# x W0 of 24 groups by feature in 512 columns, a different place for it in the slot, and a reordered SyncE queue in a two-layer graph network

### Which function is being tuned?

```python
def _L0_gnn_ref(x, adj, weight, bias):              # first layer
    y = einsum('nm,bmd->bnd', adj, x)
    return einsum('bnd,do->bno', y, weight) + bias   # weight is W0

def _L1_gnn_ref(x, in_mat, out_mat, ...):            # second layer, in_mat = out_mat = adj
    h = x
    for _ in range(3):
        a = einsum('nm,bmd->bnd', adj, h)
        av = concatenate([a, a], axis=-1)
        z = sigmoid(lin(av, w3) + lin(h, u3))
        r = sigmoid(lin(av, w4) + lin(h, u3))
        hv = tanh(lin(av, w5) + lin(r * h, u5))
        h = (1 - z) * h + z * hv
    return h

x = layernorm(x + _L0_gnn_ref(x, adj, W0, b0))
x = layernorm(x + _L1_gnn_ref(x, adj, adj, ...))
# x: (128, 128, 256) = (batch, node, feature), adj: (128, 128), all float32
```

### Which lines change?

For groups 8 to 31, x W0 is computed with W0 as the stationary side and x as the moving side: twelve matmuls of 512 columns, whose result lies by feature. VectorE therefore transposes x by another pattern, and after the product transposes `ps_l` back in 32 by 32 blocks into `h0_blocks` (`product_blocks`, two instructions); SyncE writes that to the new `xw_scratch` and reads it back by quadrants into `h_t`, and ScalarE and VectorE split it from there rather than from PSUM. The product is issued one slot earlier and behind W4 rather than behind U3; the turn of x for groups above 8 is one slot earlier as well, while the graph matmuls of the product stay in their slot. The copy of x and the copy of the product on ScalarE (`turned_high`, `product_high`) stand at the end of their slots, behind `update_gate`. The sum on VectorE is two instructions. SyncE writes the new move behind the graph result, and reads the graph result and the new move ahead of the state, h0 and x. In the start, the bias row is spread by a matmul of 128 rows (ones by a matrix that is zero but for the bias in its first row) between the second and third batch of the first graph product.

```diff
@@ -55,16 +55,22 @@
     LATER = range(FOUR, GROUPS)
     WHOLE, HALVES = (slice(0, COLS),), (slice(0, COLS // 2), slice(COLS // 2, COLS))
     FIRST_PRODUCTS = {FOUR: 2, FOUR + 1: 4, FOUR + 2: 6}
-    TURN = {g: g - FOUR if g < FOUR + 2 else STEPS * g - 16 for g in LATER}
-    PRODUCT = {g: FIRST_PRODUCTS[g] if g in FIRST_PRODUCTS else STEPS * g - 12 for g in LATER}
-    SUM = {g: PRODUCT[g] + 1 for g in LATER}
-    MEASURE = {g: PRODUCT[g] + 2 for g in LATER}
-    NORM = {g: PRODUCT[g] + 3 for g in LATER}
+
+
+    BY_FEATURE = range(2 * FOUR, GROUPS)
+    TURN = {g: g - FOUR if g < FOUR + 2 else STEPS * g - 16 - (g > 2 * FOUR) for g in LATER}
+    READ = {g: STEPS * g - 15 if g in BY_FEATURE else TURN[g] + 1 for g in LATER}
+    PARTS = {g: FIRST_PRODUCTS[g] if g in FIRST_PRODUCTS else STEPS * g - 12 for g in LATER}
+    PRODUCT = {g: PARTS[g] - (g in BY_FEATURE) for g in LATER}
+    BACK = {g: PRODUCT[g] for g in BY_FEATURE}
+    SUM = {g: PARTS[g] + 1 for g in LATER}
+    MEASURE = {g: PARTS[g] + 2 for g in LATER}
+    NORM = {g: PARTS[g] + 3 for g in LATER}
     BLOCKS_AT = {g: 6 if g == FOUR else NORM[g] for g in LATER}
 
     def group_at(s, stage, behind=0):
 
-        for g in LATER:
+        for g in stage:
             if stage[g] + behind == s:
                 return g
         return None
...
@@ -178,9 +184,9 @@
         x_pass = x_total, x_neg_mean, sb("x_spread", [P, G])
         out_pass = sb("out_total", [P, G]), sb("out_neg_mean", [P, G]), sb("out_spread", [P, G])
         ident = sb("ident", [P, P])
-        bias_row, bias_one, ones = sb("bias_row", [P, D]), sb("bias_one", [1, D]), sb("ones", [1, P])
-
-        h0_scratch, x_scratch = scratch("h0_scratch"), scratch("x_scratch")
+        bias_row, bias_one, ones = sb("bias_row", [P, D]), sb("bias_one", [P, D]), sb("ones", [P, P])
+
+        h0_scratch, x_scratch, xw_scratch = scratch("h0_scratch"), scratch("x_scratch"), scratch("xw_scratch")
         h_scratch, a_scratch = some(2, scratch, "h_scratch"), some(2, scratch, "a_scratch")
 
         def bank_pair(name):
...
@@ -410,6 +418,18 @@
                     sp.wait_ge(h_blocks_ready, nth_move[g - H_RING, STEPS - 1] + 1)
                 to_quadrants(h_t[g % H_RING][:, :, :, :], x_scratch, x_moved)
 
+            def write_xw(g):
+                n = g - BY_FEATURE[0]
+                sp.wait_ge(xw_blocks_ready, n + 1)
+                if n >= 1:
+                    sp.wait_ge(xw_moved, n * MOVED)
+                to_dram(xw_scratch, h0_blocks[:, :, :], xw_written)
+
+            def read_xw(g):
+
+                sp.wait_ge(xw_written, (g - BY_FEATURE[0] + 1) * 16)
+                to_quadrants(h_t[g % H_RING][:, :, :, :], xw_scratch, xw_moved)
+
             def store_last():
 
                 sp.wait_ge(last_half, 1)
...
@@ -449,22 +469,26 @@
 
             for s in range(END + 1):
                 h0_next = group_at(s, BLOCKS_AT, 1) if s + 1 >= FOUR else s + 1
-                x_next = group_at(s, TURN, 1)
+                x_next, x_landing, xw_next = group_at(s, TURN, 1), group_at(s, READ), group_at(s, BACK, 1)
 
                 if FOUR <= s + 1 < SLOTS:
                     write_a(s + 1)
+                if xw_next is not None:
+                    write_xw(xw_next)
                 if h0_next is not None:
                     write_h0(h0_next)
                 if x_next is not None:
                     write_x(x_next)
+                if FOUR <= s + 1 < SLOTS:
+                    read_a(s + 1)
+                if xw_next is not None:
+                    read_xw(xw_next)
                 for g in output_at(s, 1):
                     read_h(nth_move[g, STEPS - 1])
-                if FOUR <= s + 1 < SLOTS:
-                    read_a(s + 1)
                 if h0_next is not None:
                     read_h0(h0_next)
-                if x_next is not None:
-                    read_x(x_next)
+                if x_landing is not None:
+                    read_x(x_landing)
                 if h0_next in first_state:
                     read_h0_again(h0_next)
                 for g in result_at(s, STORE, LAST_STORE):
...
@@ -546,6 +570,15 @@
 
                 pe.wait_ge(y_added, after(g - 1))
                 pe.wait_ge(xt_lo_ready, g - FOUR + 1)
+                if g in BY_FEATURE:
+                    for o in range(C):
+                        for n, (v, w) in enumerate(((ax_hi, w0_hi), (ax_hi, w0_lo), (ax_lo, w0_hi))):
+                            for c in range(C):
+                                mm = pe.matmul(ps_l[:, o, :], w[:, c, o * P:(o + 1) * P], v[:, c, :],
+                                               start=n == 0 and c == 0, stop=n == 2 and c == C - 1,
+                                               skip_group_check=True)
+                    mm.then_inc(xw_done, 1)
+                    return
                 hi, lo = by_batch_and_chunk(ax_hi), by_batch_and_chunk(ax_lo)
                 for b in range(G):
                     for c in range(C):
...
@@ -654,20 +687,26 @@
                 split_product(ps_h, "u5", rh_hi, rh_lo, False, True, h_done, rh_parts)
 
             def first_layer(s):
-                if (g := group_at(s, PRODUCT)) is not None:
+                if (g := group_at(s, PRODUCT)) is not None and g not in BY_FEATURE:
                     first_product(g)
                 if (g := group_at(s, SUM)) is not None:
                     graph_of_product(g)
 
+            def first_layer_by_feature(s):
+                if (g := group_at(s, PRODUCT)) in BY_FEATURE:
+                    first_product(g)
+
 
             pe.wait_ge(idle_ready, 1)
             for _ in range(8):
                 pe.matmul(ps_a[:, 0, 0:P], ident[:, :], ident[:, :], start=True, stop=True)
-            pe.wait_ge(bias_in_s, 16)
-            pe.wait_ge(ones_ready, 1)
-            pe.matmul(ps_l[:, 0, 0:D], ones[:, :], bias_one[:, :], start=True, stop=True).then_inc(bias_spread, 1)
             pe.wait_ge(adj_in, 16)
             for b in range(G):
+                if b == G // 2:
+
+                    pe.wait_ge(bias_in_s, 16)
+                    pe.wait_ge(ones_ready, 1)
+                    pe.matmul(ps_l[:, 0, 0:D], ones[:, :], bias_one[:, :], start=True, stop=True).then_inc(bias_spread, 1)
                 first_graph(0, range(b, b + 1))
             first_weights(0, range(G // 2))
             first_weights(0, range(G // 2, G))
...
@@ -694,6 +733,7 @@
                 state_product(s)
                 first_layer(s)
                 r_product(s)
+                first_layer_by_feature(s)
                 candidate_product(s)
                 gates(s)
 
...
@@ -729,10 +769,17 @@
             def turned_high(g):
                 act.wait_ge(y_done, after(g - 1))
                 act.wait_ge(x_moved, (g - FOUR + 1) * MOVED)
+                if g in BY_FEATURE:
+                    copy(in_quadrants(ax_hi), chunks_first(h_t[g % H_RING])).then_inc(xt_hi_ready, 1)
+                    return
                 copy(by_batch_and_chunk(ax_hi).rearrange("p r (j e) -> p j r e", e=Q),
                      h_t[g % H_RING][:, :, :, :].rearrange("p j c (b e) -> p j (c b) e", e=Q)).then_inc(xt_hi_ready, 1)
 
             def product_high(g):
+                if g in BY_FEATURE:
+                    act.wait_ge(xw_moved, (g - BY_FEATURE[0] + 1) * MOVED)
+                    copy(flat(ax_hi), flat_blocks(h_t[g % H_RING])).then_inc(xw_hi_ready, 1)
+                    return
                 act.wait_ge(xw_done, g - FOUR + 1)
                 copy(flat(ax_hi), flat(ps_l)).then_inc(xw_hi_ready, 1)
 
...
@@ -953,9 +1002,9 @@
                     node_high(s + 2)
                 if 3 <= s + 1 < SLOTS and s != 1:
                     state_high(s + 1)
-                if (g := group_at(s, PRODUCT, -1)) is not None and g > FOUR:
+                if (g := group_at(s, PRODUCT, -1)) is not None and g > FOUR and g not in BY_FEATURE:
                     turned_high(g)
-                if (g := group_at(s, PRODUCT)) is not None:
+                if (g := group_at(s, PRODUCT)) is not None and g not in BY_FEATURE:
                     product_high(g)
                 if s < SLOTS:
                     reset_gate(s)
...
@@ -973,6 +1022,10 @@
                     first_rows(ROWS.index(s))
                 if s < SLOTS - 1:
                     update_gate(s)
+                if (g := group_at(s, PRODUCT, -1)) in BY_FEATURE:
+                    turned_high(g)
+                if (g := group_at(s, PARTS)) in BY_FEATURE:
+                    product_high(g)
                 if (g := group_at(s, MEASURE)) is not None:
                     first_spreads(g)
                 for g in early_output_at(s, MEAN):
...
@@ -1048,12 +1101,23 @@
                     dve.wait_ge(x_written, (earlier[-1] - FOUR + 1) * 16)
                 if not turned_in_a_blocks(g):
                     dve.wait_ge(h0_written, 16 * (FOUR + len([k for k in LATER if BLOCKS_AT[k] < TURN[g]])))
```

(36 more changed lines are left out.)

### Where does the old version spend its time?

How to read it: one execution, slowest core, us unless ns; L and a number is a source line. 1 busy time by engine, 2 the same in 40 slices (tenths; PEclk the granted TensorE clock), 3 DMA queues, 4 the chain that set the end, 5 groups by cost and what they waited for, 6 DMA issues and landing times.

```text
span 1597.5 us, 21887 instructions
## 1 busy us (share of the span) xinstructions
PE 1584.8 (99%) x7402; PEld 1329.3 (83%) x7402; DVE 1393.4 (87%) x1426; ACT 1155.7 (72%) x2306; POOL 332.6 (21%) x391
## 2 busy tenths in 40 slices
PE   9999999999999999999999999999999999999997
PEld 8888888888888888888888888888888888888885
DVE  6888888889889898998989888898988898888888
ACT  4677677767777777776787777777777777776666
POOL 5111112123121221212212112212122121210023
PEclk9999999999999999999999999999999999999999
DMA  5555545765456654676636675466755567456444
GB/s 188 177 165 191 177 143 182 227 221 190 152 186 224 209 196 136 198 224 211 198 126 202 214 225 182 152 195 219 224 159 171 185 224 219 137 158 196 164 155 158
DMA packets 216209, 298.03 MB, mean 187 GB/s; under 512 B 21281, under 2 KB 184482, under 8 KB 216098
## 3 DMA queue, kind: packets, MB, share of 16 engines
q1 hardware_dynamic: 215680, 296.31, 58.0%
q10 hardware_dynamic: 418, 0.33, 0.1%
HBM read 150.28 MB, written 146.28 MB: 186 GB/s over the span
## 4 chain that ended last, share of the span: by engine, by line
PE 96%; ACT 1%; DVE 1%; SPq 1%; DMA 0%; issue 0%; POOL 0%; ACTq 0%; DVEq 0%; POOLq 0%
PE ps_r L496 48%; PE ps_h L496 32%; PE ps_al L596 8%; PE ps_al L553 5%; PE ps_al L563 2%; SPq L341 1%; PE ps_al L577 0%; PE ps_al L540 0%; DMA h_scratch_a<-h_blocks_a 0%; PE ps_h L520 0%; PE ps_al L665 0%; PE ps_al L520 0%; PE ps_h L540 0%; DMA h_landed_a<-h_scratch_a 0%; ACT result_b L809 0%
## 5 line engine op out<-in xcount | busy, mean ns | idle before, releaser
L1123 DVE STREAM_TRANSPOSE a_blocks<-ps_al 128x1024 f32<-128x1024 f32 x92 | 114.9, 1249 | 103.5 <-PE ps_al L596 103.4
L893 ACT ACTIVATE rh<-ps_r,bias_r 128x512 f32<-128x512 f32 x192 | 129.0, 684 | 87.2 <-PE ps_r L496 83.0
L711 ACT ACTIVATE rh_hi<-rh 128x512 fp32r<-128x512 f32 x192 | 119.0, 632 | 76.8 <-DVE rh L1151 76.4
L905 ACT ACTIVATE z_sb<-ps_r,bias_z 128x512 f32<-128x512 f32 x192 | 126.9, 681 | 42.3 <-PE ps_r L496 41.6
L1163 DVE TENSOR_TENSOR hv<-hv,z_sb 128x1024 f32<-128x1024 f32 x95 | 130.3, 1372 | 10.3 <-DVE hv L1160 0.5
L1001 DVE TENSOR_TENSOR rh_lo<-rh,rh_hi 128x512 fp32r<-128x512 f32 x192 | 125.9, 689 | 9.1
L909 ACT ACTIVATE hv<-ps_h,bias_h 128x512 f32<-128x512 f32 x192 | 121.1, 676 | 12.3 <-PE ps_h L496 12.3
L496 PE MATMUL ps_r<-a_hi_a,w_hi 128*128 128x512 f32 x384 | 118.6, 390 | 0.7 <-ACT rh L893 0.7
L496 PE MATMUL ps_r<-h_hi,u_hi 128*128 128x512 f32 x384 | 118.4, 390 | 0.0
L496 PE MATMUL ps_r<-a_hi_a,w_lo 128*128 128x512 f32 x384 | 118.4, 389 | 0.0
L496 PE MATMUL ps_r<-a_hi_b,w_hi 128*128 128x512 f32 x384 | 118.4, 390 | 0.0
(11 more groups left out here) (400 smaller groups left out, 4297.0 us busy)
## 6 DMA issues: line engine op xcount, KB each, us to landing
h_scratch_a<-h_blocks_a SPq DMA_DIRECT2D x48, 512.0 KB, 4.8
h_landed_a<-h_scratch_a SPq DMA_DIRECT2D x192, 128.0 KB, 2.8
h_scratch_b<-h_blocks_b SPq DMA_DIRECT2D x47, 512.0 KB, 4.2
h_landed_b<-h_scratch_b SPq DMA_DIRECT2D x188, 128.0 KB, 3.0
a_scratch_a<-a_blocks SPq DMA_DIRECT2D x46, 512.0 KB, 2.6
a_landed<-a_scratch_a SPq DMA_DIRECT2D x184, 128.0 KB, 2.9
a_scratch_b<-a_blocks SPq DMA_DIRECT2D x46, 512.0 KB, 2.7
a_landed<-a_scratch_b SPq DMA_DIRECT2D x184, 128.0 KB, 3.0
```

The lines of the kernel that those rows point to most:

```text
L711: return act.activation(dst, src, ACT.Copy)
L893: act.activation(rh[:, c, :], ps_r[:, c, :], ACT.Sigmoid, bias=bias_r[:, c:c + 1]).then_inc(r_ready, 1)
L905: act.activation(z_sb[:, c, :], ps_r[:, c, :], ACT.Sigmoid, bias=bias_z[:, c:c + 1]).then_inc(z_ready, 1)
L1123: tr = dve.transpose(flat_blocks(a_blocks).rearrange("p (x e) -> p x e", e=Q), flat(ps_a).rearrange("p (x f) -> p x f", f=Q))
```

### What were the times without the change?

| | before |
|---|---|
| median of 3 runs | 1598.5 us (1597.77 to 1599.91) |
| the profiled execution, its own time | 1599.32 us |
| span in the profile | 1597.5 us |
| TensorE busy | 1584.8 us, 99% |
| VectorE busy | 1393.4 us, 87% |
| ScalarE busy | 1155.7 us, 72% |
| GpSimd busy | 332.6 us, 21% |
| chain that ended last | TensorE 96%, ScalarE 1%, VectorE 1% |
| moved by DMA | 298.03 MB, mean 187 GB/s |

### Faster or slower?

The kernel needs nearly the same time, 0.34% less.

| | before | changed |
|---|---|---|
| median of 7 runs | 1597.61 us (1597.12 to 1599.91) | 1592.99 us (1592.57 to 1593.77) |
| profiled execution, its own time | 1599.32 us | 1593.76 us |
| span in the profile | 1597.5 us | 1592.0 us |
| TensorE matmuls | 7402 | 7114 |
| VectorE busy | 1393.4 us | 1412.4 us |

The ratio of the runs is 0.9966, with a 95% interval of 0.9956 to 0.9976 (the two medians of the table stand at 0.9971, inside it): the changed kernel is faster by some 0.3%, 4.6 us in the medians and 5.5 us in the spans of the two profiled executions.

What follows compares the result with a forecast made beforehand. The prediction took TensorE to bound the kernel: 0.15 + 0.03 us saved in each of 24 groups gives 4.3 us, with the start and added VectorE and DMA work at no cost or gain. It forecast 1594.4 us, range 1592.5 to 1600.0.

Steps and rivals of the forecast that it cites:

- the one forecast: TensorE, x W0 and W4 behind it: twelve matmuls of 512 columns save 0.15 + 0.03 us per group, 4.3 us over 24.
- a mere change of place with no gain: In the start, the bias matmul only changes place, so it gains nothing.
- 0.5 us to spare and 12 us at risk: Ahead of U5: late VectorE could cost 0.5 us in 24 slots, giving about 1606 us; slower had chance 0.16.
- The reason given: ScalarE: product copy stands behind tanh, so its low part ends about 3.0 us into the slot; VectorE runs 3 us late.
- The prediction's own sum: Whole kernel: 24 groups at 0.18 us give 4.3 us saved; the predicted time was 1594.4 us.
- terms that it had left at nothing: Start: no gain from the bias matmul; ahead of U5: an estimated 0.5 us to spare, so no wait for r h.
- the 30 that were reckoned: VectorE: two added transposes per group, about 1.25 us together, some 30 us over the run.

### Why the prediction had the size right and the sum wrong

**The main cause of the outcome.** The changed kernel took 1592.99 us against 1597.61, ratio 0.9966 (0.9956 to 0.9976). The main cause is the one forecast: x W0 in twelve matmuls of 512 columns takes 2.72 us of TensorE's chain and not 2.87, and the twelve matmuls of W4 no longer take 0.03 us more: 0.18 us for each of 24 groups, 4.32 us. The lengths of the slots (a slot is one step of one group) show it: before, a slot with the product and one without were 17.86 and 14.96 us, now they are 17.68 and 14.96. The other parts showed no gain without it: the old kernel was not measurably faster with the start changed alone (ratio 0.9999, 0.9990 to 1.0009) nor with the start and the order of the graph read together (1.0008, 0.9999 to 1.0017). On top of it they count: with the old read order the changed kernel took 1595.95 us (ratio 0.9982), with the old start 1593.99 (0.9974, an interval that overlaps the 0.9956 to 0.9976 of the whole change).

**The change of the start was called a mere change of place with no gain. That step failed.** In the start the bias is spread by a small matmul, of one row ahead of the first graph product before, of 128 rows in its middle now. Slot 3 began 2.14 us earlier in the changed kernel's trace. Before, two bias matmuls of one row took 1.22 us and the sixteen matmuls behind them 3.99 us; in the changed kernel the bias matmuls took 0.60 us and the sixteen 2.37. With one row ahead of the graph product, these first matmuls take twice their time in some executions and not in others. Three traces of kernels with that order were taken, two with the long start (slot 3 at 78.00 and 78.25) and one with the short (75.92), and the ten timed runs of the changed kernel with that old start fell in two groups of five, 1592.82 to 1593.15 and 1594.84 to 1595.88 us. With 128 rows ahead of the product (1592.83 to 1594.01), with one row in the later place (1593.04 to 1594.35) and with both as in the change (1592.57 to 1593.77) there was no second group. So the change takes away the long case of the start, worth 2.1 us when it occurs and about 1 us on average here, where it came in five runs of ten. Either half of it, the rows or the place, was enough in six timed runs and one trace each; with long starts as frequent as five in ten, six runs without one would come by chance once in 64. Why one row in that place matters is not shown. The trace of before was of an execution with that start (1599.32 us, 1.7 above its median), and five of the seven timed runs of before lie at 1597.77 or below: the spans, which differ by 5.5 us, hold all of the long start and the medians, which differ by 4.6, little of it. The old kernel's own runs lie in two groups too: of 29, twelve from 1596.56 to 1597.99, sixteen from 1599.01 to 1601.75 and one between. What differs is when the clock rises. The list of clock records begins with full clock at 9.91 and 10.08 us in the two traces with the long start, and between 4.38 and 6.79 us in the eight others; matmuls ahead of that time take about twice as long as behind it, the ratio of the two levels of TensorE's clock, 1.2 and 2.4 GHz. That the clock stood at the lower level before the first record is read from the durations. The Trainium skill, page "TensorE: Matmul & The Clock Gate", Part 1, says that the array starts at half rate and that the number of slow matmuls at the start varies between runs of the same kernel; the two groups of five agree with the second, and the first sixteen matmuls of the run, 3.78 us in both kernels where the sixteen of x_in_b take 1.95, agree with the first.

**The place and the price of the wait ahead of U5.** U5 is the product of r h that closes a slot. The prediction saw that VectorE would be late with r h and put it in the slot that holds the graph product of x W0, with 0.5 us to spare and 12 us at risk. In the trace the high part of r h was ready at least 1.3 us ahead of U5 in those slots. TensorE did wait for r h, but in the slots ahead, those that lost the product, and only in the twelve of them in which VectorE makes two transposes of states ahead of r h: 15.04 or 15.05 us rather than 14.96, and once 15.52. That is 1.51 us in the changed kernel's trace and 0.8 to 1.05 us in those of its three variants of the bias matmul. The 15.52 has another cause beside the transposes: in that slot ScalarE waited 1.55 us for a late state shortly ahead of r. The reason given was wrong as well: the copy of the product was taken to stand behind tanh, but `update_gate`, behind which it stands, is the sigmoid of z, and the copy runs ahead of tanh (828.69 against 831.24 us). Its low part is ready 3.6 us before TensorE needs it (831.01 against 834.60). What tightened these slots is that 2.90 us of TensorE's work ahead of U5 left them: in one such slot the high part of r h was ready 12.8 us into the slot before and U5 began at 15.1; in the changed kernel it was ready at 12.4 and U5 began at 12.2. With the output transposes moved behind r h the wait for r h all but vanished, from 13 places to one (0.2 us), but the kernel became 13 us slower, as the state reached the move queue late and TensorE waited for r instead.

**SyncE's order had no term in the sum. It needed one.** The change reads the graph result (and the product turned back) ahead of the output state. Putting the output state's read back in front, with the rest of the change kept, cost 3.0 us of median (1595.95 us, ratio 0.9982), or 2.6 us by the ratios; between the two traces 1.8 us of the difference lies in the slots and 0.8 us in a start that was longer by chance. The same order on the kernel before made it slower (ratio 1.0014, 1.0005 to 1.0023). It brought something only together with the new form and place of the product. Reading the graph result first makes the state land late: ScalarE waited 33.6 us longer for it over the span of the old kernel, in slots of 14.96 us that leave no room. In the changed kernel the state lands later as well (43.8 us of waits against 19.4 with the old order), but the product fills just those slots, they are 17.68 us, and what shows in the time is the gain on the side of the graph result (19.3 us of waits against 63.1). In those slots the high part of r h was ready at least 1.7 us ahead of U5 in the changed kernel, and 0.2 us in the tightest of the kernel before. That the longer slot is what absorbs the late state is read from these traces; moving the product alone was not tried.

**The sum, put right.** From the traces: 4.3 us for the form, 2.1 for a start that is slow in part of the executions, 0.6 in slot 86, less 1.5 for r h. The prediction's own sum, 4.3 us off 1598.5, gives 1594.2 us; the 0.2 us up to its 1594.4 have no term. The form was sized rightly. Beyond it the forecast came near by luck, as terms that it had left at nothing offset each other: the start, worth 1 to 2 us, and the wait for r h, worth 0.8 to 1.5 us. VectorE's busy time rose by 19.0 us and not by the 30 that were reckoned. The share of slot 86 is not settled: it varied between 15.05 and 15.61 us in traces with the new form and order, and between 15.57 and 15.95 with the old form. Nor is it settled why the start alone did not speed up the median of the old kernel, whose ten runs then spread from 1596.72 to 1600.27 us without two groups; its trace shows one wait of 2.0 us for late moves in slot 56, but whether such waits are likelier after an early start was not tested.

**What the matmuls cost beside their columns.** 24 matmuls of 256 columns in 2.87 us are 119.6 ns each, and twelve of 512 in 2.72 us are 226.7. The 256 columns more cost 107.1 ns, 0.42 ns each, which is one clock at 2.4 GHz; so about 12.5 ns of each matmul stand beside its columns, and twelve fewer save 0.15 us. The Trainium skill, page "TensorE: Matmul & The Clock Gate", section "Back-to-back issue gap", states 2.5 ns for an isolated matmul at full clock and says that streams of weight loads and matmuls come out otherwise; an estimate from the 2.5 ns would be 0.03 us a group and 0.7 us for all. This trace differs, with 12.5 ns, and the measurement decides.

### What carries over to other kernels?

Wider matmuls with the same total of columns saved only the fixed part of each, here about 13 ns apiece, so where the product lands matters nearly as much: work moved from one slot to another lengthens one and tightens the other, and both have to be checked against what arrives late in them. Reordering a move queue is not good or bad by itself; the same order was worth 2 to 3 us with the product in the slot where the state arrives late, and without it made the kernel slower by 0.14%. And a start in which the first matmuls are slow in part of the executions shows as two groups in the timed runs, so one trace of it is not a measure.

### What did the runs show that was not expected?

The bias matmul of one row ahead of the first graph product gave two different starts: ten runs of one program fell in two groups 2.07 us apart, and in the traces of three kernels with that order its two instructions took 1.22 us in two and 0.85 in the third, and the eight matmuls behind them 2.08 us or 1.16. All three began the bias matmul at 4.70 us; the record of the full clock begins at 9.91 and 10.08 us in the first two and at 5.06 in the third, while the clock that the profile's views print is 1.00 from the start in all of them. With 128 rows in the same place the two took 1.06 us, and the six timed runs stayed within 1.2 us of each other.
